# Experts chosen from shifted logits, a reordered routing table, a later second inversion and first rows on VectorE

**Trace summary.** How to read it: one execution, slowest core, us unless ns; L and a number is a source line. 1 busy time by engine, 2 the same in 40 slices (tenths; PEclk the granted TensorE clock), 3 DMA queues, 4 the chain that set the end, 5 groups by cost and what they waited for, 6 DMA issues and landing times.

```text
span 335.4 us, 9950 instructions
## 1 busy us (share of the span) xinstructions
PE 268.9 (80%) x3518; PEld 247.9 (74%) x3518; DVE 217.7 (65%) x633; ACT 191.1 (57%) x584; POOL 193.8 (58%) x208
## 2 busy tenths in 40 slices
PE   0066888999999999975118999988998999999950
PEld 0055677888888888754007999978997999999940
DVE  1657999898988977662755877796664444444310
ACT  1217887989898988960205444553774555455510
POOL 5788548677878545245025455574665666664350
PEclk9999999999999999996557999997999999999995
DMA  3761004422613031314603133335452224341000
GB/s 95 235 263 38 15 26 132 115 73 81 205 43 112 29 109 44 106 32 116 235 16 96 29 58 51 59 40 139 98 109 45 49 44 59 53 56 18 2 1 0
DMA packets 18432, 26.21 MB, mean 78 GB/s; under 512 B 6704, under 2 KB 14608, under 8 KB 18384
## 3 DMA queue, kind: packets, MB, share of 16 engines
q1 hardware_dynamic: 11088, 17.29, 16.3%
q0 software_dynamic: 7296, 8.28, 13.6%
HBM read 19.65 MB, written 7.01 MB: 79 GB/s over the span
## 4 chain that ended last, share of the span: by engine, by line
PE 55%; DVE 12%; POOL 10%; ACT 8%; issue 7%; DMA 4%; DVEq 0%; POOLq 0%; ACTq 0%
PE bank L1048 20%; PE bank L1287 19%; ACT probs L512 5%; POOL xn L383 3%; DMA h<-in_word,ids_sb 3%; PE bank L1071 3%; PE bank L1042 3%; PE bank L1089 3%; POOL rstd L375 2%; PE bank L1043 2%; DVE negmax L789 2%; POOL xn L392 2%; POOL h L358 2%; DVE t_lo L730 1%; DVE stage L927 1%
## 5 line engine op out<-in xcount | busy, mean ns | idle before, releaser
L461 POOL DMA_INDIRECT out<-y,idx_out x34 | 55.7, 1638 | 52.8 <-DVE y L1002 50.8
L1287 PE MATMUL bank<-e,stage 128*128 x408 | 74.5, 333 | 0.8 <-DVE yb L998 0.8
L599 ACT ACTIVATE stage<-bank,b_sb 128x128 f32<-128x128 f32 x204 | 57.1, 368 | 25.9 <-PE bank L1048 25.5
L1287 PEld LDWEIGHTS bank<-e,stage 128*128 128x128 f32 x408 | 66.3, 192 | 1.0 <-issue 1.0
L1048 PE MATMUL bank<-xg_hi,w 128*128 128x128 f16 x612 | 62.7, 223 | 0.0
L1048 PE MATMUL bank<-xg_lo,w 128*128 128x128 f16 x408 | 60.7, 223 | 0.0
L512 ACT ACTIVATE probs<-bank,negmax 128x128 f32<-128x128 f32 x192 | 53.7, 408 | 5.0 <-DVE negmax L789 4.9
L1048 PEld LDWEIGHTS bank<-xg_hi,w 128*128 128x128 f16 x612 | 53.3, 100 | 0.4
L449 POOL DMA_INDIRECT xg<-xrows,idx_in x34 | 35.9, 1056 | 26.5 <-DVE idx_in L940 16.5
L998 DVE TENSOR_TENSOR yb<-bank,b_sb 128x192 f32<-128x192 f32 x34 | 12.2, 358 | 54.1 <-PE bank L1287 49.4
L579 ACT ACTIVATE xg_hi<-bank 128x256 f16<-128x256 f32 x34 | 13.1, 384 | 56.8 <-PE bank L1043 56.8
(11 more groups left out here) (201 smaller groups left out, 654.4 us busy)
## 6 DMA issues: line engine op xcount, KB each, us to landing
w_f<-in_wexp SPq DMA_DIRECT2D x8, 768.0 KB, 4.5
e<-in_wexp SPq DMA_DIRECT2D x8, 576.0 KB, 4.5
out<-h SPq DMA_DIRECT2D x16, 96.0 KB, 1.7
xrows<-xn SPq DMA_DIRECT2D x16, 96.0 KB, 1.7
stage<-in_wqkvp SPq DMA_DIRECT2D x2, 576.0 KB, 4.2
b_sb<-in_b SPq DMA_DIRECT2D x1, 768.0 KB, 4.5
xg<-xrows,idx_in POOLq DMA_INDIRECT x34, 3.2
out<-y,idx_out POOLq DMA_INDIRECT x34, 3.6
```

The lines of the kernel that those rows point to most:

```text
L461: pool.indirect_dma_start(out=out, out_offset=bass.IndirectOffsetOnAxis(ap=idx_out[:, o:o + 1], axis=0), in_=y[:, o % YB, :], in_offset=No ...
L599: ins = act_e.activation(act[:, par, f * P:(f + 1) * P], bank[:, 2 * par + half, (f % 3) * P:(f % 3 + 1) * P], ACT.Gelu, bias=b1_sb[:, ds( ...
L1287: ins = pe.matmul(to, act[:, 1 - par, c * P:(c + 1) * P], wide(e_2[:, ds(found[o], 1), c * D:(c + 1) * D]), start=(c == 0), stop=(c == FC ...
```

**Timings so far.**

| | before |
|---|---|
| time, median of 3 | 337.01 us (336.96 to 338.54) |
| profiled execution | 337.46 us, span 335.4 us |
| PE busy | 268.9 us (80%) |
| VectorE (DVE) busy | 217.7 us (65%) |
| GpSimd (POOL) busy | 193.8 us (58%) |
| ScalarE (ACT) busy | 191.1 us (57%) |
| chain that ended last | PE 55%, DVE 12%, POOL 10%, ACT 8%, issue 7%, DMA 4% |

**Computes.**

```python
capacity = int(CAP_FACTOR * N / EC)                  # 2048 / 4 = 512
pc = softmax(h @ Wsc + bsc);  pmax_c = max(pc);  route_c = argmax(pc)
dropped = _drop_mask(route_c, pmax_c, capacity)      # rank by pmax_c within its expert >= capacity
scale_c = pmax_c / pmax_c
common = expert_mix(h, route_c, W1c, b1c, W2c, b2c) * scale_c
pu = softmax(h @ Wsu + bsu);  route_u = argmax(pu);  scale_u = max(pu) / max(pu)
unique = expert_mix(h, route_u, W1u, b1u, W2u, b2u) * scale_u
out = common + dropped * unique                      # an expert: gelu(x @ W1 + b1) @ W2 + b2
```

**Change tried.** The bias of the routers becomes a row of the routers' weights (the filling of the second norm's rows is 1 instead of 0). The expert is chosen by comparing the shifted logits with zero instead of comparing probabilities; the softmax runs beside. The counts of the first table start from that choice, the probabilities are worked out while they run, the tile bounds come from comparisons in place of integer shifts, and one of the two products of the first table is made by GpSimd. The gather's list is read from the bank directly. The list of tile experts is made after the one-hots in the first table. For the second table, the inversion stands one tile later on TensorE, and the 15 experts are looked up in five parts of three. At the start VectorE makes the normalised rows of sequence 0, and GpSimd's tables of constants are made ahead of the loop instead of behind it. The diff, cut to its core:

```diff
@@ GpSimd @@
             roots(1)
-            first_norm(0)
             word_rows(3)
...
             embedding(4)
+            for table, pattern, base, each in ((iota_s, [[1, P]], 0, 0), (iota_t, [[1, TC]], 0, 0),
+                                               (token1, [[P, NT]], 1, 1), (iota_m, [[1, STEPS]], 1, 0),
+                                               (ranked, [[-1, E]], E, 0), (iota_r, [[P, NT]], 0, 0)):
+                pool.iota(table[:, :], pattern=pattern, base=base, channel_multiplier=each,
+                          allow_small_or_imprecise_dtypes=True).then_inc(s_const, 1)
...
             each_step(body)
-            (four iotas: iota_s, iota_t, token1, iota_m)
+            pool.wait_ge(s_pperm_in, 1)
+            pool.tensor_tensor(oh_m[:, :, 1, 0:TC], oh_t[:, :, 0:TC],
+                               scale_c.unsqueeze(2).broadcast_to([P, NT, TC]), ALU.mult).then_inc(s_pperm, 1)
@@ ScalarE (the same in VectorE and TensorE) @@
-                if t == TC - 1:
+                if TC - 5 <= t < TC:
                     act_e.wait_ge(s_route, 2)
-                    lookup(mybir.EngineType.Activation, found, TC, TU)
+                    lookup(mybir.EngineType.Activation, found, TC + 3 * (t - TC + 5), 3)
@@ VectorE @@
+            def first_rows():
+                dve.wait_ge(s_rs, 2)
+                for lo, to in ((0, 0), (P, D)):
+                    dve.tensor_scalar(xn[:, 0, to:to + D - lo], h[:, 0, lo:], mv[:, 1, 1, 0:1], rstd[:, 1, 1:2],
+                                      ALU.subtract, ALU.mult).then_inc(s_xn, 1)
             def body(i):
+                if i == -2:
+                    first_rows()
...
-            own(dve.tensor_tensor(logits[:, :, :], logits[:, :, :],
-                                  br_sb[:, :].unsqueeze(1).broadcast_to([P, NT, 2 * E]), ALU.add))
...
+            own(dve.tensor_reduce(top[:, :], by_router, AX, ALU.max))
+            dve.tensor_tensor(lg[:, :, :], by_router, spread(top[:, :], R2), ALU.subtract).then_inc(s_shifted, 1)
+            dve.wait_ge(s_shifted, 1)
+            own(stt(out=chosen[:, :, :], in0=lg[:, :, :], scalar=0.0, in1=in_order(ranked[:, :], R2),
+                    op0=ALU.is_ge, op1=ALU.mult))
+            own(dve.tensor_reduce(first[:, :], chosen[:, :, :], AX, ALU.max))
+            dve.tensor_tensor(ohx[:, 0:NT, :], chosen_c, spread(first_c, NT), ALU.is_equal).then_inc(s_ohx, 1)
+            own(dve.tensor_tensor(oh[:, :, :], chosen[:, :, :], spread(first[:, :], R2), ALU.is_equal))
+            dve.wait_ge(s_ex, 1)
+            own(dve.tensor_reduce(den[:, :], ex[:, :, :], AX, ALU.add),
+                dve.tensor_reduce(ex_max[:, :], ex[:, :, :], AX, ALU.max))
...
             (the chain of eq, seen, oh and valid, tokv, scv of the first table goes)
+            def route_ranks(u):
+                dve.wait_ge(s_pre, u + 1)
+                own(dve.tensor_tensor(pos3[:, :, :], pre, ohx[:, 0:NT, :], ALU.mult),
+                    dve.tensor_tensor(held[:, :, :], bank[:, 7, NT * E:(NT + 1) * E].unsqueeze(2).broadcast_to([P, E, NT]),
+                                      iota_r[:, :].unsqueeze(1).broadcast_to([P, E, NT]), ALU.is_gt))
+                    own(dve.tensor_reduce(ends[:, 0, E:], held[:, :, :], AX, ALU.add),
+                        dve.tensor_reduce(slot_i[:, 0, :], pos3[:, :, :], AX, ALU.add))
+                own(dve.tensor_tensor(ends[:, 1, E:], ends[:, 0, E:], ends[:, 0, E - 1:2 * E - 1], ALU.add),
+                    dve.tensor_scalar(slot_lo[:, :], slot_i[:, 0, :], P - 1, None, ALU.bitwise_and))
...
             def route_out(u):
                 dve.wait_ge(s_inv, u + 1)
+                dve.tensor_scalar(idx_in[:, t0:t0 + n_t], bank[:, 7, 256:256 + n_t], -1.0, 0.0, ALU.add,
+                                  ALU.max).then_inc(s_route, 1)
                 own(dve.tensor_copy(inv[:, :, 0:n_t], ...))
-                dve.tensor_scalar(idx_in[:, t0:t0 + n_t], inv[:, 0, 0:n_t], -1.0, 0.0, ALU.add,
-                                  ALU.max).then_inc(s_route, 1)
...
-            route_in(0)
-            route_tiles(0)
-            route_one_hots(0)
+            probabilities_1()
+            probabilities_2()
+            route_ranks(0)
+            route_tiles(0)
+            probabilities_3()
+            probabilities_4()
+            one_hot_hi(0)
+            one_hot_of(0, token1[:, :], TC)
+            one_hot_lo().then_inc(s_perm, 1)
+            route_experts(0)
             route_out(0)
...
                 if t == LEVELS + 2:
+                    route_kept()
+                    route_ranks(1)
                     route_tiles(1)
+                    route_experts(1)
                 if t == LEVELS + 3:
-                    route_one_hots(1)
-                if t == LEVELS + 4:
+                    one_hot_hi(1)
+                    one_hot_of(0, tokv[:, :], TU)
+                    one_hot_of(1, scv[:, :], TU)
+                    one_hot_lo().then_inc(s_perm, 1)
+                if t == LEVELS + 5:
                     route_out(1)
@@ TensorE @@
                 pe.wait_ge(s_perm, u + 1)
+                if u == 0:
+                    pe.wait_ge(s_pperm, 1)
...
-                if t == LEVELS + 4:
+                if t == LEVELS + 5:
                     invert(1)
@@ host @@
-    laid["wr"] = np.stack([wr[:P], np.concatenate([wr[P:], np.zeros_like(wr[P:])])]).transpose(1, 0, 2)
+    laid["wr"] = np.stack([wr[:P], np.concatenate([wr[P:], br, np.zeros_like(wr[P + 1:])])]).transpose(1, 0, 2)
```

More of the change, by code:

```diff
@@ L76, in build @@
 def build(nc, ids, types, word, pos, type_emb, gamma, beta, wqkvp, b_proj,
-          wr, br, wexp, b1, b2, xrows, out):
+          wr, wexp, b1, b2, xrows, out):
     with ExitStack() as ctx:
@@ L96, in build @@
         iota_m = sb("iota_m", [P, STEPS], F32)
+        ranked = sb("ranked", [P, E], F32)
+        iota_r = sb("iota_r", [P, NT], F32)
         ids_sb = sb("ids_sb", [P, NT], I32)
@@ L105, in build @@
         wr_sb = sb("wr_sb", [P, 2, 2 * E], F32)
-        br_sb = sb("br_sb", [P, 2 * E], F32)
         b1_sb = sb("b1_sb", [P, 2 * E, FC], F32)
@@ L159, in build @@
         rec = sb("rec", [P, R2], F32)
-        pr = sb("pr", [P, R2, E], F32)
+        ex_max = sb("ex_max", [P, R2], F32)
         pmax = sb("pmax", [P, R2], F32)
-        eq = sb("eq", [P, R2, E], F32)
-        seen = sb("seen", [P, 2, R2], F32)
         oh = sb("oh", [P, R2, E], F16)
@@ L166, in build @@
         scale = sb("scale", [P, R2], F32)
-        pm_c = sb("pm_c", [P, NT], F32)
+        chosen = sb("chosen", [P, R2, E], F32)
+        first = sb("first", [P, R2], F32)
+        held = sb("held", [P, E, NT], F32)
         keys = sb("keys", [P, NT, E], F32)
@@ L179, in build @@
         ohx = sb("ohx", [P, NT + 1, E], F16)
-        tot = sb("tot", [P, E], F32)
-        tiles_i = sb("tiles_i", [P, E], I32)
         ends = sb("ends", [P, 3, 2 * E], F32)
@@ L186, in build @@
         pos3 = sb("pos3", [P, NT, E], F32)
-        slot = sb("slot", [P, NT], F32)
-        slot_i = sb("slot_i", [P, NT], I32)
+        slot_i = sb("slot_i", [P, 2, NT], I32)
         slot_hi = sb("slot_hi", [P, NT], I32)
         slot_lo = sb("slot_lo", [P, NT], I32)
-        slot_hf = sb("slot_hf", [P, NT], F32)
         slot_lf = sb("slot_lf", [P, NT], F32)
@@ L195, in build @@
         scv = sb("scv", [P, NT], F32)
+        scale_c = scale[:, :].rearrange("p (i r) -> p i r", r=2)[:, :, 0]
         st = stage
@@ L252, in build @@
         s_ex = sem("s_ex")
+        s_top = sem("s_top")
+        s_shifted, s_pperm_in, s_pperm = sem("s_shifted"), sem("s_pperm_in"), sem("s_pperm")
         s_ohx, s_pre, s_perm, s_inv = sem("s_ohx"), sem("s_pre"), sem("s_perm"), sem("s_inv")
@@ L262, in build @@
         s_Y, s_yb, s_y = sem("s_Y"), sem("s_yb"), sem("s_y")
-        N_CONST = 9
+        N_CONST = 11
         wide = lambda t: t.rearrange("p t d -> p (t d)")
@@ L300, in _ @@
             sp.dma_start(wr_sb[:, :, :], wr).then_inc(s_biases, 16)
-            sp.dma_start(br_sb[:, :], br.broadcast_to([P, 2 * E])).then_inc(s_biases, 16)
             sp.dma_start(b1_sb[:, :, :], b1).then_inc(s_biases, 16)
@@ L566, in _ @@
             each_step(body)
-            act_e.wait_ge(s_r, 3)
+            act_e.wait_ge(s_shifted, 1)
             act_e.activation(ex[:, :, :], lg[:, :, :], ACT.Exp).then_inc(s_ex, 1)
@@ L619, in _ @@
             for n in range(2):
-                dve.memset(xn2[:, n, D:DX], 0.0).then_inc(s_zero, 1)
+                dve.memset(xn2[:, n, D:DX], 1.0).then_inc(s_zero, 1)
             dve.wait_ge(s_emb, 16 * 3)
@@ L843, in own @@
                 dve.wait_ge(s_r, count[0])
-            dve.wait_ge(s_lg, NT)
-            dve.wait_ge(s_biases, 16 * 3)
             by_router = logits[:, :, :].rearrange("p i (r e) -> p (i r) e", r=2)
             spread = lambda t, n: t.unsqueeze(2).broadcast_to([P, n, E])
-            own(dve.tensor_tensor(logits[:, :, :], logits[:, :, :],
```

(105 more changed lines are left out.)

**Estimate beforehand.** Chains between engines, not one engine, were taken to bound the program where the change acts. Gains of 3.6 + 3.0 + 0.6 + 1.0 = 8.2 us gave 328.8 us, range 325.5 to 332.5.

**Effect.** The kernel now needs 2.7% less time.

The changed kernel takes 328.65 us (328.09 to 328.95, 4 runs) and the kernel before 337.24 us beside it: a ratio of 0.9728 (95% interval 0.971 to 0.9747), 8.6 us faster. Its profiled execution took 328.67 us, with a span of 326.8 us.

| stretch | before | after | change |
|---|---|---|---|
| start to the copy of the last logits | 158.33 | 157.78 | -0.55 |
| last logits to the gather's list | 13.65 | 10.65 | -3.00 |
| the list to the second products of tile 1 | 11.74 | 12.09 | +0.35 |
| tile 1 to tile 8 | 30.50 | 30.50 | 0 |
| tile 8 to tile 12 (second inversion) | 20.95 | 17.59 | -3.36 |

A forecast was written before the change was run, and what follows sets the result against it.

The forecast's parts named there:

- the lookup in five parts gains 0.6 us: Expert tiles: looking up 15 experts left TensorE 1.58 us idle; splitting it in five was counted at 0.6 us gained.
- slower end: Tables and lookups: GpSimd's product stalls, second table starves TensorE beyond 2.65 us, short lookups stop it; 339 us, slower chance 0.04.
- the routing chain gains 3.6 us: Last logits to first gather's list: earlier counts, a product on GpSimd, fewer conversions and a direct list take off 3.6 us.
- five operations of about 0.3 us: Routing chain: maximum, subtraction, mark, maximum and comparison take about 1.6 us, so counts start about 3.2 us earlier.
- the product moved to GpSimd: Routing chain, first table: one of two 0.44 us products goes from VectorE to GpSimd.
- the later inversion gains 3.0 us and leaves 1.1 us of waiting: Second table: a tile later, most of TensorE's 2.65 us wait and slower pace goes; 3.0 us gained, 1.1 us waiting left.
- the loss: After the second inversion's wait TensorE works slower: 2.89 instead of 2.17 us in the first multiplication by second weights alone.
- the start gains 1 us through the earlier gather: Start: VectorE makes the first normalised rows instead of GpSimd, and the earlier word gather gains about 1 us.
- 0.5 us was estimated: Start: VectorE makes the first rows in about 0.5 us instead of 3.25 us.
- this gains TensorE little: Start: VectorE must split weights before it can go on, so the first product gains little.

**Why the time fell by 8.6 us, and which steps of the prediction held.**

The time fell from 337.24 to 328.65 us because four waits of TensorE became shorter. TensorE itself is busy nearly as long as before (267.3 us after, 268.9 us before). The largest gain is at the inversion of the second table, 3.36 us with what the clock lost behind the wait; then the routing chain ahead of the first gather, 3.00 us, the lookup of the last 15 experts, 1.78 us, and the start, 1.0 us in the two traces compared.

The prediction was 328.8 us, from gains of 3.6 us in the routing chain, 3.0 us at the inversion, 0.6 us at the lookup and 1.0 us at the start. That it came within 0.2 us is in part luck. The four gains measured 9.1 us in the traces, not 8.2 us, and 0.5 us went in places that the prediction did not name: the first embedded rows came 0.45 us later, the way from the gather's list to the first tile took 0.35 us more, and the end 0.29 us less.

**That the lookup in five parts gains 0.6 us: mis-sized.** It gained 1.78 us. The prediction counted 0.6 of the 1.58 us of idle time and gave no reason; its slower end has each short lookup stop TensorE anew. Three registers at a time cost TensorE no idle time; with all 15 in one piece at the last common tile again it stood for 1.66 us, the stretch took 1.85 us more and the kernel 329.76 us. The Trainium skill, "Advanced Engine Details and Errata", section Engine Queue Depths, gives TensorE a queue of 64 instructions. That products already queued run on while a short lookup is made, and not long enough for 15 registers, would fit the traces, but it is argued: no run here varied the length of a part, or the tile of a whole lookup.

**That the routing chain gains 3.6 us: too much, with one term at fault.** The table of experts that the counts need was ready 3.2 us earlier, as predicted from five operations of about 0.3 us. Put behind the softmax again, it came late enough to delay the ranks, each row's place in its expert, by 1.2 us (330.02 us in all), so overlap is 1.2 us of the gain. The term that failed is the product moved to GpSimd, counted at 0.44 us. It gained nothing: VectorE's large one-hot, beside it, took 2.79 us instead of the 2.28 us of the kernel before.

```profile
167.78 2.28 DVE L927 TENSOR_TENSOR stage<-slot_lf,iota_s 128x2048 f16<-128x2048 f32 x1
```

With the product on VectorE the one-hot took 2.29 us, and the way from the first one-hot to the inversion was 3.63 us instead of 3.74 us. GpSimd's product ran from 164.44 to 165.43 us, and 165.43 us plus the one-hot's own 2.2 us is the 167.6 us at which it ended: it seems to have waited for the product's end. The Trainium skill, "SBUF — State Buffer", section SBUF: two separate sides, says that a VectorE operation with two SBUF inputs and a GpSimd operation that reads SBUF exclude each other for a whole instruction: the one that starts first keeps the port, and the other waits. The trace agrees in size and in time.

**That the later inversion gains 3.0 us and leaves 1.1 us of waiting: right in size, incomplete in cause.** 3.36 us were gained and 0.87 us are left. But the place is not all of it. With the inversion put back one tile earlier in the changed kernel the hole (TensorE's idle time there) was 2.08 us, the clock did not fall, and the stretch from tile 8 to tile 12 lost 1.18 us; the other 2.2 us belong to the new table, whose one-hots end sooner for a hole of 2.08 instead of 2.65 us. With the later place alone in the old kernel, the stretch gained 2.84 us and the time 1.7 us. Both count the same 1.65 us: what TensorE lost in the old kernel behind its hole, at a granted clock of 0.72 on average, in both of its traces. In the chain of the first, the products behind the hole took 2.65 and 2.69 us:

```profile
227.94 2.65 PE bank L1048 x30
230.59 2.69 PE bank L1287 x12
```

In the second they took 2.46 and 2.88 us; in tiles at the upper level they take 1.68 and 2.01 us. Either edit alone kept the clock at its upper level, in one trace each. The prediction named the loss and gave it to the place alone.

**That the start gains 1 us through the earlier gather: right in direction, its size open.** From the first addition to the last logits the traces before and after differ by 1.00 us. But this distance lies between 148.76 and 149.61 us in the six traces with VectorE's first rows, and between 149.57 and 150.38 us in the four with GpSimd's: 0.8 us apart in the mean, and a trace of one kind can equal one of the other. Part of the spread goes with the clock: in the two traces of the first kind above 149.5 us it fell at about 150 us, ahead of the last logits, and in the other four at 152 us or later. At the first row maxima of attention, counted from the first addition, the two kinds lie clear of each other, 16.1 to 16.9 us against 17.3 to 17.4 us. The gather of the fourth sequence's words started 6.4 us after the first addition instead of 9.9 us (15.44 less 9.02, 18.42 less 8.57), as the prediction has it. With the first rows made on GpSimd again the kernel took 329.51 us (328.04 to 330.05), 0.9 to 1.1 us more, which is not clear of the spread of the runs. VectorE made the first rows in 0.66 us where 0.5 us was estimated, and that this gains TensorE little also held: the first products started at 20.05 us in the new trace and 20.07 us in the old one, or 11.03 and 11.50 us after the first addition.

**The slower end** that the prediction named, at 339 us, had one part that came true, GpSimd's product and VectorE's one-hot in each other's way, but the price was 0.5 us of one operation and not a stall of the chain. The second table did not starve TensorE longer than 2.65 us (0.87 us are left, and 2.08 us with the old place), and the short lookups stopped it nowhere.

What stays open: whether the old kernel loses the 1.65 us behind its hole in every execution, and so why the later place alone gained 1.7 us in time and 2.84 us in its stretch; and why the kernel with the product on VectorE took 329.61 us though its routing stretch was no longer.

**What to carry to other kernels.**

Price a hole in TensorE's work with what follows it: 2.65 us of waiting cost 4.3 us here, and an edit that only shortened it, to 2.08 us, gained 2.2 us. Two edits that keep the same loss away can't be credited with it twice. And before an operation is handed to GpSimd to take it off VectorE, look at what VectorE runs in the same moment: here the help cost a little more than it saved (3.74 us with it, 3.63 us without).

**What the runs showed of the hardware that was not expected.**

Among the expert tiles, TensorE's granted clock stayed at its upper level (2.4 GHz) behind holes of 0.87, 1.43, 1.66 and 2.08 us, and went to the lower one (1.2 GHz) for a time behind the holes of 2.65 us, in both traces that have one. The length of one hole does not decide it, though. Near the start, with the first rows on GpSimd again in the changed kernel, the clock fell behind a hole of 1.68 us, and in the kernel before it stayed up behind one of 1.65 us at the same place. At the end of the loop over the sequences, with the softmax put first, it fell at about 150 us, where no wait of TensorE in the 20 us before was longer than 0.76 us (the column after the five engines falls from 1.00 to 0.51):

```profile
146.00:150.10 4.10, 2.69 (x33) 1.87 (x25) 2.43 (x11) 1.37 (x4) 2.15 (x4) 1.00 0.25 80
150.10:156.00 5.90, 3.78 (x18) 3.19 (x18) 1.11 (x5) 0.38 (x1) 4.25 (x6) 0.51 0.21 64
```

The restart of TensorE after the routing stage differs from trace to trace for the same program. The first tile's 30 products took 3.20 and 2.73 us in two traces of the changed kernel, at the lower clock to a different point, and the way from the gather's list to the second products of tile 1 lay between 11.6 and 12.9 us in the traces of this case. Differences of about 1 us between two kernels with such a restart are better read from the stretch that was changed than from the time.

At the start GpSimd needed 2.01 us for a piece of 64 columns while VectorE split weights beside it, and 1.14 us for one of 192 columns ahead of it, in the changed kernel with the first rows on GpSimd again.
